# Causal attention with a channel mix on one core: unread TensorE products in the pauses at the two ends

**Trace summary.** The page is one execution under the profiler, slowest core; times in us unless marked ns, Lnnn a source line. Parts: engine busy times, 40 slices in busy tenths (PEclk is TensorE's granted clock), DMA queues, the critical chain, the costliest instruction groups (busy, mean ns, idle before and its releaser), DMA issues. The chain is left out here.

```text
span 1615.0 us, 47201 instructions
## 1 busy us (share of the span) xinstructions
PE 1528.7 (95%) x16896; PEld 1138.7 (71%) x16896; DVE 1330.5 (82%) x4827; ACT 1184.1 (73%) x1976; POOL 1130.3 (70%) x1641
## 2 busy tenths in 40 slices
PE   5899999999999999999999999999999999999985
PEld 3677777777777777777777777777777777777633
DVE  6778888888888888888888888888888888888851
ACT  4477787777788777778777777877777787777641
POOL 5477767777777767877676777777777777767521
PEclk9899999999999999999999999999999999999956
DMA  4234445334454433444443344454334445433401
GB/s 134 65 68 106 110 115 121 96 82 101 98 118 114 117 95 77 110 95 119 117 116 83 80 108 106 115 121 108 84 86 111 106 114 122 106 82 78 108 14 36
DMA packets 92713, 159.11 MB, mean 99 GB/s; under 512 B 30016, under 2 KB 62912, under 8 KB 92480
## 3 DMA queue, kind: packets, MB, share of 16 engines
q1 hardware_dynamic: 92480, 156.10, 40.5%
HBM read 18.61 MB, written 16.78 MB: 22 GB/s over the span
## 5 line engine op out<-in xcount | busy, mean ns | idle before, releaser
L621 DVE CUSTOM_DVE_ANT_0 top<-top,causal 128x512 f32<-128x512 f32 (+3 forms) x2048 | 949.7, 521 | 200.3 <-PE top L718 199.9
L533 ACT ACTIVATE probs<-score 128x1024 f32<-128x1024 f32 x640 | 656.0, 1025 | 258.0 <-PE score L735 252.6
L421 POOL TENSOR_SCALAR_AFFINE_SELECT probs<-probs 128x256 f32<-128x256 f32 (+1 forms) x896 | 396.1, 468 | 274.8 <-ACT probs L533 274.6
L718 PE MATMUL top<-k_stack,q_stack 63*128 63x512 f32 (+3 forms) x2048 | 399.8, 346 | 23.3 <-DVE maxes L621 17.9
L735 PE MATMUL score<-q_stack,k_stack 64*128 64x128 f32 (+3 forms) x2048 | 358.7, 336 | 24.3 <-ACT probs L533 24.0
L718 PEld LDWEIGHTS top<-k_stack,q_stack 63*128 63x128 f32 x2048 | 237.6, 186 | 170.5 <-DVE maxes L621 101.9
L758 PE MATMUL attn<-probs,v_ones 128*17 128x512 f32 (+3 forms) x4096 | 333.1, 444 | 0.9 <-POOL probs L421 0.9
L621 DVE DVE_READ_ACCUMULATOR2_ANT maxes<- 128x1 f32 x2048 | 291.2, 142 | 0.0
L735 PEld LDWEIGHTS score<-q_stack,k_stack 64*128 64x128 f32 x2048 | 216.2, 189 | 38.3 <-ACT probs L533 32.9
L811 PEld LDWEIGHTS bank<-w_o,mix_k 64*128 64x128 f32 x1536 | 147.9, 189 | 42.1 <-issue 41.6
L811 PE MATMUL bank<-w_o,mix_k 64*128 64x256 f32 x1536 | 160.8, 285 | 13.1 <-POOL mix_k L387 12.9
(11 more groups left out here) (81 smaller groups left out, 2209.9 us busy)
## 6 DMA issues: line engine op xcount, KB each, us to landing
q_stack<-split_a SPq DMA_DIRECT2D x192, 256.0 KB, 4.5
k_stack<-split_b SPq DMA_DIRECT2D x192, 256.0 KB, 6.1
x_in<-x SPq DMA_DIRECT2D x32, 512.0 KB, 3.9
o_c<-o_cols SPq DMA_DIRECT2D x256, 64.0 KB, 2.3
out<-total SPq DMA_DIRECT2D x32, 512.0 KB, 2.9
q_stack<-shifts SPq DMA_DIRECT2D x512, 2.0 KB
dens<-o_cols SPq DMA_DIRECT2D x128, 8.0 KB
o_inv<-dens SPq DMA_DIRECT2D x64, 16.0 KB
```

Of the source, the lines that this page charges most:

```text
L421: ins = nc.gpsimd.affine_select(out=view, in_=view, compare_op=ALU.is_ge, fill=0.0, base=0, pattern=[[0, view.shape[1]], [1, P]], channel_ ...
L533: nc.scalar.activation(probs[:, (NS * b + j) % NPB, :, :], score[:, :, :], ACT.Exp).then_inc(exp_done, 1)
L621: ins = nc.vector.tensor_tensor_reduce(out=part, in0=part, in1=causal[:, SEQ - keys:SEQ], scale=1.0, scalar=LOWEST, op0=ALU.add, op1=ALU.m ...
L718: ins = nc.tensor.matmul(top[u][:, at:at + keys], qs[rows_of, at_pair, tile * P:(tile + 1) * P], ks[rows_of, at_pair, 0:keys], start=True, ...
```

**Starting point.**

- median of 3 runs: 1615.63 us
- profiled execution, its time: 1617.04 us
- its span: 1615.0 us
- mean granted TensorE clock: 0.977
- TensorE busy: 1528.7 us (95%)
- VectorE busy: 1330.5 us (82%)
- ScalarE busy: 1184.1 us (73%)
- GpSimd busy: 1130.3 us (70%)

**Computes.**

```python
def reference(X, q_proj, k_proj, v_proj, o_proj, W_r, W_k, W_v, mu_r, mu_k):
    xn = _layernorm(X, axis=-1)
    # attention
    scores = jnp.einsum('bhqk,bhsk->bhqs', q, k) * scale      # q, k, v: projections of xn
    scores = jnp.where(causal, scores, -jnp.inf)
    attn_out = jnp.einsum('bhqs,bhsk->bhqk', jax.nn.softmax(scores, axis=-1), v)
    attention = jnp.einsum('hdv,bhsv->bsd', o_w, attn_out)
    # channel mix; x_prev is xn moved by one token
    r = jax.nn.sigmoid(jnp.einsum('btc,dc->btd', mu_r * xn + (1.0 - mu_r) * x_prev, W_r))
    k = jnp.einsum('btc,dc->btd', mu_k * xn + (1.0 - mu_k) * x_prev, W_k)
    mix = r * jnp.einsum('btc,dc->btd', jnp.square(jax.nn.relu(k)), W_v)
    return X + attention + mix
```

**Modification.** TensorE gets products whose results nobody reads. Each call of `extra` alternates between the two halves of 64 rows and between two destinations. There are 40 on the identity, 128 columns wide, before the first turn; 64 of 256 columns after the first batch's transposes; 12 after each of the 20 steps of turn 31 (in two banks for steps 0 to 9, in the banks of the tops from step 10 on); and four times 32 in turn 32, each behind a wait for one event of the closing work.

```diff
--- before.py
+++ after.py
@@ -237,7 +237,7 @@
         o_scaled, o_hi, o_split = sem("o_scaled"), sem("o_hi"), sem("o_split")
         inv_ready, stored = sem("inv_ready"), sem("stored")
         q_stacked, k_stacked = sem("q_stacked"), sem("k_stacked")
-        maxes_cleared = sem("maxes_cleared")
+        maxes_cleared, extra_done = sem("maxes_cleared"), sem("extra_done")
 
         maxes_turned, shift_in = [sem(f"maxes_turned{n}") for n in range(2)], [sem(f"shift_in{n}") for n in range(2)]
         max_filled = [sem(f"max_filled{u}") for u in range(2)]
@@ -815,6 +815,44 @@
                     if u == 1 and n == len(upper) - 1:
                         ins.then_inc(filled[finished[0], finished[1]], 1)
 
+            def extra(dst, count, lhs, rhs):
+
+                for _ in range(count):
+                    for u in range(2):
+                        rows_of = slice(HALF * u, HALF * (u + 1))
+                        ins = nc.tensor.matmul(dst[u], lhs[rows_of, :], rhs[rows_of, :], start=True, stop=True)
+                return ins
+
+            tops = [top[u][:, 0:D] for u in range(2)]
+            w_lhs, w_rhs = weight["q"][:, 0, 0, 0:P], weight["q"][:, 0, 1, :]
+
+            def at_the_end(b, j):
+                if b == BATCH - 1 and j < NS // 2:
+                    if j == 0:
+                        pe.wait_ge(drained["wv", 1], BATCH)
+                        pe.wait_ge(drained["op", 1], BATCH - 2)
+                    ins = extra([bank[bank_of[slot]][:, 0:D] for slot in (("wv", 1), ("op", 1))], 6, w_lhs, w_rhs)
+                    if j == NS // 2 - 1:
+                        ins.then_inc(extra_done, 1)
+                if b == BATCH - 1 and j >= NS // 2:
+                    if j == NS // 2:
+                        pe.wait_ge(extra_done, 1)
+                        for u in range(2):
+                            pe.wait_ge(max_drained[u], NS * BATCH)
+                    extra(tops, 6, w_lhs, w_rhs)
+                if b == BATCH and j == LAG:
+
+                    pe.wait_ge(o_copied, GROUPS * BATCH)
+                    extra(tops, 16, w_lhs, w_rhs)
+                    pe.wait_ge(inv_ready, BATCH)
+                    extra(tops, 16, w_lhs, w_rhs)
+                    pe.wait_ge(o_inv_spread, BATCH)
+                    extra(tops, 16, w_lhs, w_rhs)
+                    pe.wait_ge(o_scaled, CH * BATCH)
+                    extra(tops, 16, w_lhs, w_rhs)
+
+            extra([top[u][:, 0:P] for u in range(2)], 20, ident, ident)
+
             def turn(b, parity):
                 if b == 0:
                     pe.wait_ge(attn_cleared, 1)
@@ -838,6 +876,10 @@
                             transposes(begun, b)
                         else:
                             halves(begun, finished, b)
+                    if b == -2 and any(begun == ("xT", 1, 2) or finished == ("xT", 1, 2) for begun, finished in PE_WORK.get(j, [])):
+                        pe.wait_ge(weights_split, 1)
+                        extra(tops, 32, w_lhs, w_rhs)
+                    at_the_end(b, j)
 
             run(turn)
 
```

**Outcome.** Faster: a run takes 0.69% less time than it did.

| | before | after |
|---|---|---|
| median | 1617.11 us (4 runs, 1615.41 to 1622.15) | 1603.87 us (4 runs, 1602.57 to 1605.55) |
| profiled execution, its span | 1615.0 us | 1603.5 us |
| mean granted clock | 0.977 | 0.995 |
| TensorE busy | 1528.7 us | 1539.6 us |

The ratio is 0.9931, with a 95% interval of 0.9907 to 0.9955: some 11 us less. TensorE is busy for 11 us more and the kernel ends 11.5 us earlier.

A forecast was written before the change was run, and what follows sets the result against it. TensorE and VectorE share the bound mid-run; TensorE at half clock bounds the last full turn. End minus 4 and 1 more, turn 31 minus 3 plus 1, start minus 2: together minus 9, 1606.5 us, range 1598 to 1615.

The forecast's parts named there:

- The closing products: End of the kernel: the 48 output products, 8.8 us at half clock, were to take some 4.7 us, minus 4 us.
- The last extra lot: Before the closing products: the extra 32 products were to last 2.1 us and fit under the last attention output's split.
- The last attention lot: End of the kernel: the last lot of attention products was to gain another 1 us.
- Turn 31: Last full turn: minus 3 us over some 15 half-speed steps, from about 2.6 to about 2.4 us each; about 1 us lost elsewhere.
- steps that ran at full clock already: Last full turn: the extra products were to cost about 1 us in the steps already at full clock.
- The start: First batch: 18 unpaired products, at half speed before, were to save 3 us once warmed up, of which 2 counted.
- The strongest way to the other side: Last full turn: 12 products a step don't hold the clock and cost up to 1.5 us each; 1631 us; slower, chance 0.14.

**Why the prediction was right in direction and near in size.**

The forecast was 1606.5 us, 9 us less; it measured 1603.87 us, and about 11 us less by the ratio (0.9931, 0.9907 to 0.9955). Range and direction held. The main cause is what was forecast: TensorE's clock. With the extra products it stands at 1.00 through turn 31 and the closing products; before, it stood at 0.50 from about 1538 to 1576 us in turn 31 and again in the closing products. The waits of the change without its products gave a ratio of 0.9991 (0.9968 to 1.0014): no gain that can be told from zero, and at most 5 us. The times say the same of every execution: of 48 runs of the kernel before, the six under 1610 us had a mean granted clock of 0.986 to 0.988, and the twelve over 1619 us 0.971 to 0.978. That the total came so near is partly luck: the terms were off by up to 4.3 us, not all to one side, and the trace that priced turn 31 had the slowest of the courses that were traced.

- **The closing products, forecast 8.8 to 4.7 us: right.** They took 8.93 us before and 5.16 us after. With only the four lots of 32 products in the last turn kept they also took 5.16 us, and without those lots 7.81 to 8.93 us. The last extra lot lasts 2.18 us and ends 0.6 us before the split of the attention output is done, so it is hidden, as forecast. The last attention lot was to gain 1 us and gained 0.6.

- **Turn 31, forecast minus 3 us and plus 1 us: the mechanism was right, the term too small.** The prediction took 2.6 us for a step at half clock and 2.4 us for a step with extra products. The traces had 41.31 / 15 = 2.75 us and 33.98 / 15 = 2.27 us for steps 0 to 15. So 7.3 us came back there instead of 3. The cost in steps that ran at full clock already was 1.56 us (7.15 to 8.71 us for steps 15 to 19), where 1 us was forecast. The extra products of a step are issued ahead of scores that ScalarE waits for, so part of their time shows.

- **What the prediction didn't see at all: turn 31 has no fixed time without the extra products.** It treated the one trace as what happens every time. Steps 0 to 19 took 48.46, 45.17, 44.03, 42.64 and 42.62 us in five kernels whose turn 31 had no extra products, as the clock fell and came back at other moments, and 42.71, 42.69 and 42.65 us in the three that had them. The extra products do not make the turn faster than its luckiest course; against that they even lose 0.7 us up to the last copy (42.7 + 4.07 against 42.6 + 3.41). They take the unlucky courses away. With start and closing part kept and turn 31 left bare, the kernel took 1600.92 to 1614.56 us in 12 runs, against 1600.87 to 1605.74 us in 6 for the whole change: 5.1 us by the means, 6.6 us by the ratios. A sentence of the Trainium skill bears on it, in "TensorE: Matmul & The Clock Gate", Part 1 ("The HAM clock gate"): how many products at a kernel's start run at the low clock differs from run to run, with the phase of the activity monitor. It is said of the start. Here the start shows it (below), and turn 31 has such a spread too; that the phase is its cause is not shown by any run.

- **The start, forecast minus 2 us: right in size, wrong in its count.** It spoke of 18 unpaired products at half speed. Only the first six are unpaired; they went from 2.89 to 1.62 us. The next twelve are two halves that run beside each other, 2.93 us before, 1.66 to 1.67 us in three kernels with the start part and 2.85 us in the first trace of the change, where the clock fell again at about 21.3 us. On average the first tops (the first products of the attention) came at 42.74 us with the start part (four traces) and at 45.15 us without it (four traces): 2.4 us. The kernel with the start part alone gained more by its times, a ratio of 0.9962 (0.9934 to 0.999), which is 6.1 us and anything from 1.6 to 10.7.

- **The strongest way to the other side**, that twelve products a step don't hold the clock and only cost, did not come: the granted clock was 1.00 through turn 31 in all three traces of kernels that had them.

- **The sum.** For the two traces of before and after, whose spans differ by 11.5 us: start 1.4, steps 0 to 15 7.3, steps 15 to 19 minus 1.6, last copy 0.6, closing products 3.8. In the mean of the runs: about 2.4 for the start and 3.8 for the closing products, both from traces, and about 5 for turn 31, from the times of the kernels with and without it. The times of the three parts, each kept alone, give 6.1, 3.4 and 4.5 us for start, turn 31 and closing part, 14 us together against 11 to 12 for the whole; each of the three is uncertain by 3 to 5 us.

- **What stays open.** The five traces without extra products in turn 31 average 44.58 us, which would make that part worth 1.9 us in these steps, while the times say 5 to 6.6, uncertain by some 3 us. Five of twelve executions of the kernel with a bare turn 31 lay at 1600.9 to 1607.2 us and seven at 1611.5 to 1614.6; a distance of some 7 us is what the slowest and the quickest traced course differ by (48.46 + 4.68 against 42.62 + 3.41 us). That the seven took the slow course fits, and their mean granted clocks say so too: 0.977 to 0.985, against 0.986 to 0.991 for the five quick ones. But no trace of one of the seven exists, so where in the kernel the clock was low in them is not shown. And the 1490 us between the first tops and turn 31, where all eight programs are alike, took 1488.1 to 1493.0 us, so single runs can't settle a microsecond or two.

**What to carry to other kernels.**

Where a trace shows a granted clock of half in a stretch, look at what TensorE did just before the clock fell, not at its busy share afterwards, when the slower products fill the waits. If it had begun to wait for other engines, unread products in a free bank can hold the clock. Place them behind the work that others wait for, and ahead of a known wait; in a stretch that would keep its clock they cost part of what they last, here 1.56 us over four steps, whose 48 extra products last some 3.3 us (an estimate from the 2.17 us that 32 of them took). Look at several executions before pricing such a stretch: its cost may be a spread and not a number, and the gain is then partly the spread taken away.

**What the runs showed that was not expected.**

- The clock stood at 0.50 while TensorE was busy 18.44 of 20 us (1540 to 1560 us before), and at 1.00 in the same window after with 18.10 us busy. These two shares are not alike: at half clock the products take nearly twice as long (24 attention products of one shape took 1.49 us at 1.00 and 2.76 us at 0.50) and fill the waits. The clock fell at about 1538 us. TensorE had been busy without a break from 1520 to 1530 us, but only 5.26 of the 7 us after that:

```profile
1525.00:1530.00 5.00, 5.00 (x62) 4.16 (x62) 4.93 (x18) 2.58 (x3) 0.81 (x2) 1.00 0.10 18
1530.00:1535.00 5.00, 4.00 (x45) 1.97 (x37) 4.25 (x19) 3.13 (x4) 4.20 (x10) 1.00 0.33 108
1535.00:1537.00 2.00, 1.26 (x7) 0.59 (x6) 1.52 (x9) 1.02 (x1) 0.57 (x1) 1.00 0.00 0
...
1532.19 0.44 PE L718 MATMUL top<-k_stack,q_stack 63*128 63x384 f32 x1 [0.68 <-DVE maxes L621]
...
1536.50 0.49 PE L718 MATMUL top<-k_stack,q_stack 63*128 63x512 f32 x1 [0.63 <-DVE maxes L621]
```

  The rests were short ones, in which the tops waited for VectorE's maxima. With the start part alone, turn 31 bare, it was busy 3.80 of 5 us in a stretch at 1.00 (1545 to 1550 us), after which the clock fell again. So the extra products fill those rests; whether the rests or the kind of product bring the clock down was not tried. The Trainium skill, "TensorE: Matmul & The Clock Gate", in the section "HAM oscillation — how this bites in real kernels", puts the fall of the clock down to idle gaps of the engine, in its example waits for a DMA between groups of products. The 12.9 us rest ahead of the closing products agrees (the clock was at 0.50 from 1593 us on, inside the rest, and the products took 8.93 us). In turn 31 no rest in the 8 us before the fall was longer than 0.7 us and none was for a DMA; here the measurement decides.
- The granted clock in the record is not to be trusted at the start of these traces. It reads 1.00 from 12 to 25.6 us before, while six query products took 2.89 us there; with the products of the start part ahead the same six took 1.62 us, and the records are 1.00 too. Durations of one shape tell the level where the record doesn't.
- Four lots of 32 products, with rests of 0.2 to 1.7 us between them, all took 2.17 to 2.18 us, and the clock stood at 1.00 between them (1580 to 1594 us after).
- The start depends on luck too. In a second trace of the whole change, the 64 products after the transposes took 5.92 us instead of 4.09, and the first query products started at 20.45 us instead of 19.52; the first tops still came at 43.03 us, against 43.59, as the twelve query products that followed took 1.67 us instead of 2.85.
